# A graph layer and a mixture of experts on one core: the last stage in fifty superblocks of two blocks

## The edit

The last stage gets its own list of superblocks, `SBL`, of fifty times two blocks; the earlier stages keep `SBS`. In the functions of the last stage `SBS`, `NS` and `pairs_before` become `SBL`, `NL` and `pairs_last`. The eight splits of the experts' weights move from the chunks 36, 40, ... 64 to the chunks 10, 12, 14, 16 (`w1`) and 24, 26, 28, 30 (`w2`).

```diff
+SBL = [(b, 2) for b in range(0, NB, 2)]
+NL = len(SBL)
...
-WAT = [36 + 4 * q for q in range(2 * WP)]
+WAT = [10 + 2 * q + 6 * (q // WP) for q in range(2 * WP)]
...
+def pairs_last(i):
+
+    return sum(n // 2 for b, n in SBL[:i])
+
+
 def l2_before(i, ex):
 
-    return NEXP * pairs_before(i) + ex * (SBS[i][1] // 2)
+    return NEXP * pairs_last(i) + ex * (SBL[i][1] // 2)
...
-    for t in range(NS + 2):
-        flow[0] = chunks(t) if t < NS else iter(())
-        nxt = first(t - 1, tick) if 1 <= t <= NS else iter(())
+    for t in range(NL + 2):
+        flow[0] = chunks(t) if t < NL else iter(())
+        nxt = first(t - 1, tick) if 1 <= t <= NL else iter(())
...
             def up(i, ex, tick):
-                n = SBS[i][1]
+                n = SBL[i][1]
...
             def down(i, ex, tick):
-                n = SBS[i][1]
+                n = SBL[i][1]
```

More of the change, by code:

```diff
@@ L182, in moe_order @@
                     up(i, ex + 1, tick)
-                elif i + 1 < NS:
+                elif i + 1 < NL:
                     up(i + 1, 0, tick)
@@ L1510, in Z @@
             def Z(self, i):
-                return self.Zb[i % 4][:, 0:SBS[i][1] * F]
+                return self.Zb[i % 4][:, 0:SBL[i][1] * F]
         def bank(i, name, k=0):
-            z = SBS[i][1] // 2
+            z = SBL[i][1] // 2
             return psum[6 + ({"tr": 0, "z": 2, "tt": 2 + z, "lg": 4 + z, "ct": 5 + z, "b2": 6 + z}[name] + k) % 2]
@@ L1645, in rows @@
             def rows(i, to, of, s_):
-                b0, n = SBS[i]
+                b0, n = SBL[i]
                 both(e, to[:, 0:n * F].rearrange("p (b f) -> p b f", f=F), rows3(of, b0, n), s_)
@@ L1653, in sp_last @@
             rows(0, B.xt, x, ld_xt)
-            for t in range(1, NS + 2):
-                if t < NS:
+            for t in range(1, NL + 2):
+                if t < NL:
                     if t >= 4:
@@ L1661, in sp_last @@
                 if t >= 2:
-                    b0, n = SBS[t - 2]
+                    b0, n = SBL[t - 2]
                     e.wait_ge(moe, 2 * l2_before(t - 2, NEXP))
@@ L1665, in sp_last @@
             for k in range(4):
-                e.wait_ge(st_o[k], 32 * len(range(k, NS, 4)))
+                e.wait_ge(st_o[k], 32 * len(range(k, NL, 4)))
         def pe_last(e, B, gathered):
             def chunks(t):
-                b0, n = SBS[t]
+                b0, n = SBL[t]
                 for o in range(b0 * KC, (b0 + n) * KC) if gathered else ():
@@ L1682, in first @@
                 if i:
-                    e.wait_ge(d2_o2, pairs_before(i))
+                    e.wait_ge(d2_o2, pairs_last(i))
                 for k in range(2):
@@ L1794, in first @@
                     if i and k == 0:
-                        e.wait_ge(d2_z, pairs_before(i))
+                        e.wait_ge(d2_z, pairs_last(i))
                     e.activation(B.zT[:, k * 512:k * 512 + n * R], bank(i, "tr", k)[:, 0:n * R], ACT.Copy).then_inc(d2_cp, 1)
@@ L1830, in first @@
                 if i:
-                    e.wait_ge(d2_b2, pairs_before(i))
+                    e.wait_ge(d2_b2, pairs_last(i))
                 e.activation(B.cT[:, 0:n * R], bank(i, "ct")[0:8, 0:n * R], ACT.Copy).then_inc(d2_cc, 1)
@@ L1852, in down @@
             def down(i, ex, tick):
-                for j in range(SBS[i][1]):
+                for j in range(SBL[i][1]):
                     tick()
@@ L1896, in first @@
                 for h in range(0, n, 2):
-                    e.wait_ge(d2_z, pairs_before(i) + h // 2 + 1)
+                    e.wait_ge(d2_z, pairs_last(i) + h // 2 + 1)
                     e.tensor_tensor(X[:, h * F:(h + 2) * F], X[:, h * F:(h + 2) * F], bank(i, "z", h // 2)[0:R, :], ALU.add).then_inc(d2_x1, 1)
@@ L1900, in first @@
                 yield
-                e.wait_ge(d2_x1, pairs_before(i) + n // 2)
+                e.wait_ge(d2_x1, pairs_last(i) + n // 2)
                 for j in range(n):
@@ L1966, in first @@
                 for h in range(0, n, 2):
-                    e.wait_ge(d2_b2, pairs_before(i) + h // 2 + 1)
+                    e.wait_ge(d2_b2, pairs_last(i) + h // 2 + 1)
                     e.tensor_tensor(Zs[:, h * F:(h + 2) * F], Zs[:, h * F:(h + 2) * F], bank(i, "b2", h // 2)[0:R, :], ALU.add).then_inc(d2_o2, 1)
@@ L1984, in down @@
             def down(i, ex, tick):
-                n = SBS[i][1]
+                n = SBL[i][1]
                 C, Zs = B.comb[i % 2], B.Z(i)
                 if ex == 0:
-                    e.wait_ge(d2_o2, pairs_before(i) + n // 2)
+                    e.wait_ge(d2_o2, pairs_last(i) + n // 2)
                 else:
```

## The program it belongs to

```python
def spmm_plus_eye(rows, cols, vals, X):             # 12,500 x 256
    return segment_sum(vals[:, None] * X[cols], rows) + X

def gnn(feature):
    out = spmm_plus_eye(src, dst, edge_weight, feature @ W1)
    out = relu(batchnorm(out) * gamma + beta)
    return spmm_plus_eye(src, dst, edge_weight, out @ W2)

def moe(tokens):
    probs = softmax(tokens @ router_w.T)
    combine = top-2 of probs, divided by their sum, zero elsewhere   # per node, 8 wide
    out = tokens
    for e in range(8):
        h = gelu(tokens @ w1[e] + b1[e])
        out = out + combine[:, e:e + 1] * (h @ w2[e] + b2[e])
    return out

x = x + gnn(layernorm(x))
x = x + moe(layernorm(x))
```

## Baseline

| | us |
|---|---|
| median of three runs | 4189.7 |
| the profiled execution's own time | 4180.14 |
| its span in the trace | 4178.4 |
| TensorE matmul busy | 3669.1 (88%) |
| VectorE busy | 3385.6 (81%) |
| ScalarE busy | 2995.7 (72%) |
| GpSimd busy | 2740.2 (66%) |

### Profiler output for the unedited kernel

One profiled execution on the slowest core, in us unless ns is written; L12 is line 12 of the kernel. 1 busy time (PEld: TensorE's weight loads), 2 busy tenths in 40 slices (PEclk: granted clock), 3 DMA queues, 4 the chain that ended last, 5 costly groups with the idle time before them and its releaser, 6 DMA issues.

```text
span 4178.4 us, 84339 instructions
## 1 busy us (share of the span) xinstructions
PE 3669.1 (88%) x26914; PEld 3229.0 (77%) x26914; DVE 3385.6 (81%) x9530; ACT 2995.7 (72%) x6463; POOL 2740.2 (66%) x2961
## 2 busy tenths in 40 slices
PE   1588888888868999898579999999999999999999
PEld 1588888888857777777358888888888888888888
DVE  8799999999968888788558777787777777878776
ACT  2699898998967778787346666666666666666665
POOL 0377676676755666564677777777777777777751
PEclk9999999999989999999569999999999999999999
DMA  8888888888788898996634444444444444444331
GB/s 230 278 316 325 318 327 309 327 321 310 288 299 305 301 315 305 310 317 213 191 112 119 123 119 128 119 124 123 123 123 118 128 118 123 118 128 118 115 93 39
DMA packets 308794, 857.93 MB, mean 205 GB/s; under 512 B 47937, under 2 KB 133018, under 8 KB 305852
## 3 DMA queue, kind: packets, MB, share of 16 engines
q0 software_dynamic: 140032, 442.58, 32.1%
q1 hardware_dynamic: 166148, 396.53, 29.8%
q10 hardware_dynamic: 2172, 13.35, 0.9%
HBM read 545.71 MB, written 306.56 MB: 204 GB/s over the span
## 4 chain that ended last, share of the span: by engine, by line
PE 45%; DVE 22%; DMA 11%; ACT 8%; issue 7%; POOL 6%; SPq 0%; DVEq 0%; ACTq 0%; POOLq 0%
PE ps L1767 10%; PE ps L1746 8%; PE ps L1637 6%; POOL G L1551 5%; DMA G<-h,tabT 4%; DMA msgd<-A,tabT 4%; PE ps L1465 3%; DVE S L1411 3%; DVE low L1415 2%; DMA L<-msgd 2%; ACT A L960 2%; PE ps L1694 2%; PE ps L1196 2%; DVE A L773 2%; DVE OHP L766 2%
## 5 line engine op out<-in xcount | busy, mean ns | idle before, releaser
L1551 POOL DMA_INDIRECT G<-h,tabT x1440 | 1409.5, 979 | 529.1 <-issue 393.8
L1011 POOL DMA_INDIRECT msgd<-A,tabT x432 | 525.8, 1217 | 302.4 <-ACT A L960 193.2
L960 ACT ACTIVATE A<-ps,A 128x256 f32<-128x256 f32 x1728 | 690.5, 512 | 46.8 <-PE ps L895 45.3
L1615 ACT ACTIVATE G<-G,tabT 128x256 f32<-128x256 f32 x720 | 363.1, 504 | 293.5 <-DMA G<-h,tabT 291.8
L1618 ACT ACTIVATE gH<-G,tabT 128x256 fp32r<-128x256 f32 x720 | 362.4, 503 | 217.5 <-DMA G<-h,tabT 206.4
L894 PE MATMUL ps<-winH,DT 128*128 128x256 f32 x1728 | 470.8, 305 | 27.4 <-issue 17.8
L1637 PE MATMUL ps<-G,s 128*125 128x256 f32 x1440 | 457.0, 400 | 25.1 <-ACT G L1615 23.9
L1598 DVE SCALAR_TENSOR_TENSOR gL<-G,tabT,gH 128x256 fp32r<-128x256 f32 x720 | 342.7, 477 | 137.6 <-ACT gH L1618 100.6
L1587 DVE TENSOR_SCALAR s<-tabT 128x125 fp32r<-128x125 f32 x1600 | 433.8, 333 | 0.0
L895 PE MATMUL ps<-winL,DT 128*128 128x256 f32 x1728 | 433.7, 283 | 0.0
L894 PEld LDWEIGHTS ps<-winH,DT 128*128 128x128 f32 x1728 | 331.1, 192 | 36.2 <-issue 26.1
(11 more groups left out here) (334 smaller groups left out, 10862.9 us busy)
## 6 DMA issues: line engine op xcount, KB each, us to landing
L<-msgd SPq DMA_DIRECT2D x400, 520.0 KB, 5.7
A<-sbd SPq DMA_DIRECT2D x54, 861.0 KB, 6.9
msgd<-A SPq DMA_DIRECT2D x100, 325.0 KB
G<-h,tabT POOLq DMA_INDIRECT x1440, 2.8
winR<-h SPq DMA_DIRECT2D x108, 128.0 KB
A<-in_x SPq DMA_DIRECT2D x10, 1120.0 KB
h<-A ACTq DMA_DIRECT2D x10, 1120.0 KB
acc<-h SPq DMA_DIRECT2D x10, 1120.0 KB
```

Of the source, the lines that this page charges most:

```text
L960: e.activation(M[:, n, 0:F], psum[4 + v % 4][:, (n % 2) * F:(n % 2 + 1) * F], ACT.Identity, scale=M[:, n, F + 2:F + 3]).then_inc(evc, 1)
L1011: e.indirect_dma_start(msgd, bass.IndirectOffsetOnAxis(ap=idxI[g % 4][:, t:t + 1], axis=0), msg[g % 3][:, t * 4 * RW:(t + 1) * 4 * RW], No ...
L1551: e.indirect_dma_start(B.G[c % GRL], None, of, bass.IndirectOffsetOnAxis(ap=tab3[:, m, 0:1].bitcast(I32), axis=0)).then_inc(gatl[c % GRL], 16)
L1615: e.activation(B.G[c % GRL], B.G[c % GRL], ACT.Identity, scale=w_).then_inc(g_hi, 1)
```

## Timing with the edit

Change in run time: +1.4%.

The changed kernel takes 4241.9 us (median of four runs, 4236.35 to 4249.94), where the kernel before takes 4184.2 us in the same comparison. The ratio is 1.0138, with a 95% interval of 1.0121 to 1.0154: slower by 58 us. The profiled execution has a span of 4248.2 us.

What follows compares the result with a forecast made beforehand. The prediction took GpSimd's issue of the 1,600 gathers as what sets the end, with TensorE close behind. Its sum was 4180 - 30 = 4150 us, with a range of 4095 to 4215 us.

Steps and rivals of the forecast that it cites:

- experts would begin 88 us earlier: Last stage's front: experts start after four blocks' chunks, not eight, about 88 us earlier, not all of it gained.
- the drain would stay as it is: Last 80 us, without gathers: the same two-block superblocks finish there, so this part was to stay unchanged.
- I expect steps of about 41 to 42 us, bound by gathers still: Each two-block step of the last stage: about 41 to 42 us, against 41.0 us of gathers, which still set the pace.
- The extra round of norm, routing and table loads: Last stage: one more round of layer norm, routing and activation-table loads per four blocks; no time added in the sum.
- 30 us less at the back: From 2200 to 4100 us, about 1,460 gathers at 1.28 us, not 1.30, would take 30 us less.
- The other way out that the prediction named: Router and norm hand-offs twice as often, chunks used up early: 48 steps of 43.6 us, near 4230 us; slower given 0.23.
- the two samples of a two-block step: Kernel before: 39.4 us from one bias matmul to the next, 43.6 us from one W2 product to the next.

## Review

### Why the prediction was wrong

The main cause of the measured slowdown is that ScalarE's and VectorE's work piles up in each step of two blocks, beyond what the short experts beside it cover: the work that comes once in a step whatever its size (norm, router, two table loads), and the 34 chunks of gathered messages, which are dealt out in about the first five of the eight experts. With the chunks spread over all eight the kernel took 4178.2 us, with the square root and its loads left out 4190.3 us, and with both 4146.7 us, where the changed kernel took 4241.9. Between two Gelus ScalarE has 7.0 us of table loads, waiting and chunk work, against 2.8 us of matmuls of an expert; VectorE falls behind, and TensorE waits for it for about 3 us in each step. In every third step its granted clock then falls to about half, and the gathers, which had set the pace, come to wait for it: 1.346 us each after, 1.281 us before.

- **The forecast that experts would begin 88 us earlier** held about: from the first gather to the first expert matmul it went from 190.7 to 113.9 us, 77 us.
- **The forecast that the drain would stay as it is** held: from the last gather's start to the end it took 83 us before and 85 us after.
- **The step that failed is "I expect steps of about 41 to 42 us, bound by gathers still".** They took 43.2 us on average, and what bound them was no longer the gathers but TensorE, waiting for ScalarE and VectorE. The extra round of norm, routing and table loads had been named and put at nothing in the sum. The sum had used 1.28 us per gather, 41.0 us for a step; 47 steps x 2.2 us are 103 us, and 4150 + 103 = 4253 us is near the 4248 us of the trace.
- **What these 2.2 us are.** A step at the full clock takes 42.35 us, 1.35 us over the gathers: 63 us over 47 steps. In 16 of 47 steps a stretch ran at half the clock and cost 1.14 + 1.15 = 2.3 us (twelve matmuls 2.56 us for 1.42, the next twelve 2.55 for 1.40), 37 us in all. The Trainium skill says in "TensorE: Matmul & The Clock Gate", section "What's actually happening", that the clock has two levels, 1.2 and 2.4 GHz, and follows how busy the engine has recently been. The trace agrees as far as this: 0.51, the lower level, was granted after 7 us in which TensorE was busy for 3.99. But in the step before, the same 7 us with the same 3.99 us were followed by 1.00, so that stretch alone does not tell which step loses the clock.
- **Two causes, both shown.** With the chunks of a step dealt out over all eight experts, and no work changed, the kernel took 4178.2 us and not 4241.9: the clock stayed at 1.00 and steps took 41.85 us. With the layer norm's square root and its two table loads per step left out, the kernel took 4190.3 us; with both, 4146.7 us, about the time that was forecast, with gathers at 1.279 us. So the dense chunks were worth 64 us by themselves, and the root with its loads 52 us, or 31 us once the chunks are spread.
- **That the loads do not cost their own time wherever they stand** is shown by the kernel with superblocks of four: there leaving out root and loads changed the time by less than can be measured (ratio 0.9993, 0.9983 to 1.0004), although ScalarE had 50 us less to do in 1700 us. That it is the longer experts that cover them there was not tried by itself: the gathers set the pace with four blocks, and a short delay would not show beside them.
- **The forecast of 30 us less at the back,** where the kernel before pairs two-block chunks with four-block experts, fits: with both edits, when the gathers set the pace again, they took 2085.6 us from the first to the last, before 2120.4 us.
- **The other way out that the prediction named** was right in its mechanism and nearly in its size: hand-offs twice as often, chunks used up early in each step, GpSimd with full buffers, 43.6 us for a step and 4230 us. That time does not follow from the forecast's own terms: 48 x (43.6 - 41.0) = 125 us on top of 4150 us are 4275 us, and the measured 4241.9 us lies between. This way had the smaller chance because the two samples of a two-block step in the trace before, 39.4 and 43.6 us, were taken as scatter around the gathers' 41.0 us. They came from steps at the edge, where the neighbours still had four blocks or the chunks ran out. The places for chunks (57 for 34, where there had been 75 for 68) could have been counted in the kernel's own functions, and were not. The trace before showed the price of a step too: TensorE was idle for 2.1 of the 10 us from 2555 to 2565 us, behind the router's work of a four-block step.
- **Moving the splits of the weights** had no effect that could be measured: with superblocks of four the kernel took 4189.9 us with the splits moved (ratio 1.0008, 0.9994 to 1.0022).

What stays open is how much of the 64 us is the clock's by itself: the slow steps of the changed kernel add up to about 39 us, but no run kept the clock up with the chunks as dense as there. The hand-offs of the router were not tried by themselves either.

### What to carry to other kernels

Before a software pipeline is cut into smaller steps, count what each engine does once per step and compare it with the work that covers it, in the step where it falls: a shorter start pays once, an uncovered microsecond costs in every step. When work is dealt out between other work by counted places, recount the places whenever the step's size changes, or it bunches at the front. Where TensorE is nearly full, a gap can cost about its own length once more in clock: here 2.5 us behind 3 us, in every third step.

### What the runs showed of the hardware

- The clock fell behind short gaps, but not behind each of them. After 7 us with TensorE busy for 3.99, 24 matmuls took 5.11 us, not 2.82, at a granted clock of 0.51, the lower of its two levels; in the step before, after the same 7 us with the same 3.99 us busy, they ran at 1.00. With the chunks spread, the part of the chain on ScalarE and VectorE was longer (21.3 us, not 15.1), but TensorE was busy for 13.1 of the 15.4 us from 3049 to 3064.4 us, and no window from 2200 to 4000 us showed less than 1.00.
- A table load took 1.28 us, and the Gelu behind it began 1.30 us after the load did, 1.81 us after the chunk operation ahead of it had begun (3044.39, 3044.90, 3046.20 us). The Trainium skill's "ScalarE: Activation LUTs", section "What ACT_TABLE_LOAD costs", gives 1283 ns for the load and 1380 ns more for a drain. The first agrees with this trace; no such drain shows in it, and the measurement decides here.
- Halving the columns of a matmul from 500 to 250 cost little: in the chain of the kernel before, three of them take 0.67 us at 500 columns and 0.35 us at 250. By these figures that is, as an estimate, up to 0.5 us of TensorE's time in a step of two blocks; with both edits a step took 41.2 us all the same, as two blocks did before.
